# Own layer norm interleaved with the last prefix tile and the first q, k, v, in a fused attention and ternary feed-forward kernel

## The diff under test

The prefix stage's last tile (n = 31) and the first q, k, v chunks now hold the own tiles' transposes between their matmuls; VectorE and ScalarE make the own tiles' statistics, terms and evictions in the same order. Two barriers go. The first q, k, v go chunk by chunk (q, k, v of chunk 0, then of chunk 1, ...), the others tensor by tensor as before. The transposed terms lie in one tensor Sx by chunks. 96 instead of 64 half units are summed in the Gram stage, through four buffers while their space is free. The quantising begins with the second feature tile of q, k, v. The means of the weights are finished after the first q, k, v, and GpSimd's copy of x into the output starts after the last own transpose instead of after the prefix's layer norm.

```diff
+        gm_2, = lay(192512, ("gm_2", 2 * 1024, F32))
...
-        S1, S2 = lay(0, ("S1", NE * T, BF16), ("S2", NE * T, BF16))
-        xn_h, xn_l = lay(131072 + 32768, ("xn_h", 2 * 2048, BF16), ("xn_l", 2 * 2048, BF16))
-        qkv_in, qkv_hi, qkv_lo, qb, kb, q_in, q_out = lay(
-            131072, ("qkv_in", 2048, F32), ("qkv_hi", 3 * 2048, BF16), ("qkv_lo", 3 * 2048, BF16),
-            ("qb", 2048, F32), ("kb", 2048, F32), ("q_in", 2 * 2048, F32), ("q_out", 2 * 7 * 512, FP8))
+        Sx, = lay(0, ("Sx", 2 * NE * T, BF16))
+        qkv_in, hi1, hi2, lo1, lo2, qb, kb, q_in, q_out = lay(
+            131072, ("qkv_in", 2048, F32), ("hi1", 2048, BF16), ("hi2", 2048, BF16), ("lo1", 2048, BF16),
+            ("lo2", 2048, BF16), ("qb", 2048, F32), ("kb", 2048, F32), ("q_in", 2 * 2048, F32),
+            ("q_out", 2 * 7 * 512, FP8))
+        hi0, lo0 = lay(200704, ("hi0", 2048, BF16), ("lo0", 2048, BF16))
+        qkv_hi, qkv_lo = (hi0, hi1, hi2), (lo0, lo1, lo2)
+        wq0, xna = lay(65536, ("wq0", 2048, F32), ("xna", 2 * 2048, BF16))
+        xa, = lay(98304, ("xa", 4 * 2048, F32))
+        xn_h, xo = lay(172032, ("xn_h", 2048, BF16), ("xo", 3 * 2048, F32))
+        xa_l, xo_l = xa.bitcast(BF16), xo.bitcast(BF16)
...
         def third(et, k):
-            return range(12 * et + 4 * k, 12 * et + 4 * k + 4)
+            a = 3 * (et - 1) + k
+            return range(NU * a // 45, NU * (a + 1) // 45) if et > 0 else range(0)
+        def own_tile(i):
+            return (xa, (i + 3) % 4 * 2048) if i < 6 else (xo, i % 3 * 2048)
+        def own_loaded(i):
+            return (d_xa[(i + 3) % 4], 16 * (i // 4 + 1)) if i < 6 else (d_xo[i % 3], 16 * (i // 3 - 1))
+        def own_low(i):
+            buf, at = own_tile(i)
+            return (xa_l if i < 6 else xo_l), 2 * at, (16384 if i < 6 else 12288)
+        def own_high(i):
+            return xna[:, i % 2 * 2048:i % 2 * 2048 + 2048] if i < 6 else xn_h[:, :]
+        def own_columns(i, lo, k):
+            return bass.AP(Sx, i // 4 * 16384 + lo * 8192 + k * 4096 + i % 4 * 128,
+                           [[65536, 128], [512, 8], [1, 128]])
+        def own_banks(i):
+            return [pb[k] for k in ((0, 1, 2, 3) if i < 4 else (2, 3, 6, 7) if i < 12 else (3, 7, 0, 4))]
+        def gram_slot(u):
+            k = u % 4 if u < 80 else u % 2
+            count = u // 4 + 1 if u < 80 else 21 + (u - 80) // 2
+            return (gm_in, gm_2)[k // 2][:, k % 2 * 1024:k % 2 * 1024 + 1024], d_gm[k], 16 * count
+        def gram_units(p):
+            return 0 if p < 8 else 4 if p < 28 else 2 if p < 32 else 1
+        def sum_range(et):
+            return range(96 + 20 * et, min(116 + 20 * et, 384))
...
-                t, xd = i % NT, (xp_d, xm_d)[i // NT]
-                e.dma_start(out=xs[:, i % 4 * 2048:(i % 4 + 1) * 2048], in_=xd[t * 128:(t + 1) * 128, :]
+                e.dma_start(out=xs[:, i % 4 * 2048:(i % 4 + 1) * 2048], in_=xp_d[i * 128:(i + 1) * 128, :]
                             ).then_inc(d_x[i % 4], 16)
             for i in range(NT):
                 load_x(i)
-            for i in range(64):
-                if i >= 2:
-                    e.wait_ge(s_mn, i - 1)
-                e.dma_start(out=gm_in[:, i % 2 * 1024:i % 2 * 1024 + 1024],
-                            in_=wf_d[i // 2, :, i % 2 * 1024:i % 2 * 1024 + 1024]).then_inc(d_gm[i % 2], 16)
+            def load_own(i):
+                if i in (4, 5):
+                    e.wait_ge(t_tl, 2 * (i - 3))
+                elif i >= 9:
+                    e.wait_ge(t_tl, 2 * (i - 2))
+                buf, at = own_tile(i)
+                e.dma_start(out=buf[:, at:at + 2048], in_=xm_d[i * 128:(i + 1) * 128, :]
+                            ).then_inc(own_loaded(i)[0], 16)
+            for i in range(96):
+                if i >= 4:
+                    e.wait_ge(s_mn, i - 3 if i < 82 else i - 1)
+                dst, loaded, _ = gram_slot(i)
+                e.dma_start(out=dst, in_=wf_d[i // 2, :, i % 2 * 1024:i % 2 * 1024 + 1024]).then_inc(loaded, 16)
             barrier(e, 1)
...
-            barrier(e, 2)
-            for i in range(NT, 2 * NT):
-                load_x(i)
-            barrier(e, 3)
+            load_own(0)
+            e.wait_ge(s_mn, 384)
+            for i in range(1, 4):
+                load_own(i)
+            e.wait_ge(v_red, 8 * (NE - 1))
+            e.dma_start(out=wq0[:, :], in_=wq_d[0, :, :]).then_inc(d_w3, 16)
+            load_own(4)
+            load_own(5)
+            e.wait_ge(t_s2, 8 * NE)
...
-                load_w3(wdram, 0, i)
+            load_w3(wk_d, 0, 1)
+            load_own(6)
+            load_own(7)
+            load_w3(wv_d, 0, 2)
+            for i in range(8, NT):
+                load_own(i)
             for et in range(NE):
+                if et == 1:
+                    e.wait_ge(t_th, 2 * NT)
+                    e.wait_ge(t_tl, 2 * NT)
...
+            def own_transposes(i):
+                for lo in range(2):
+                    e.wait_ge((s_xh, v_xl)[lo], NT + i + 1)
+                    if i == 0 and lo == 0:
+                        e.wait_ge(v_red, 8 * (NE - 1) + 4)
+                    if i == 4:
+                        e.wait_ge((v_tl, v_red)[lo], (8, 8 * NE)[lo])
+                    if i == 12 and lo == 1:
+                        e.wait_ge(s_k3, 1)
+                        e.wait_ge(v_kv3, 1)
+                    for k in range(2):
+                        if i > 0:
+                            e.wait_ge((s_th, v_tl)[lo], 2 * (i - 1) + k + 1)
+                        if i == 12 and lo == 0:
+                            e.wait_ge((s_th, v_tl)[k], 2 * i)
+                        bank = own_banks(i)[lo * 2 + k].bitcast(BF16)
+                        low, at, _ = own_low(i)
+                        for j in range(8):
+                            if lo:
+                                col = at + k * 2048 + j * 128
+                                src = low[:, col:col + 128]
+                            else:
+                                src = own_high(i)[:, (k * 8 + j) * 128:(k * 8 + j + 1) * 128]
+                            last = e.transpose(bank[:, j * 128:(j + 1) * 128], src, id16[:, :])
+                        last.then_inc((t_th, t_tl)[lo], 1)
...
+                            if n == 2 * NE - 1 and c == 3 and i == 8:
+                                own_transposes(3)
                         last.then_inc(t_s2, 1)
-            barrier(e, 2)
+                        if n == 2 * NE - 1 and c < 3:
+                            own_transposes(c)
...
-            for wi in range(3):
-                mean_sum(wi, pb[5 + wi])
-            e.wait_ge(v_sc, 4)
-            for i in range(NT):
-                for lo in range(2):
-                    e.wait_ge((s_xh, v_xl)[lo], NT + i + 1)
-                    for k in range(2):
-                        if i >= 2:
-                            e.wait_ge((s_th, v_tl)[lo], 2 * (i - 2) + k + 1)
-                        bank = pb[i % 2 * 4 + lo * 2 + k].bitcast(BF16)
-                        for j in range(8):
-                            col = i % 2 * 2048 + (k * 8 + j) * 128
-                            last = e.transpose(bank[:, j * 128:(j + 1) * 128],
-                                               (xn_h, xn_l)[lo][:, col:col + 128], id16[:, :])
-                        last.then_inc((t_th, t_tl)[lo], 1)
-            barrier(e, 3)
-            def project3(i, c, done):
+            def project3(i, c, done, tile=None, after=None):
                 acc = pb[i % 2 * 4 + c]
                 for dt in range(NE):
-                    mv = slice(dt * T + c * 512, dt * T + c * 512 + 512)
-                    wc = slice(i % 3 * 2048 + dt * 128, i % 3 * 2048 + (dt + 1) * 128)
-                    e.matmul(acc[:, :], qkv_hi[:, wc], S1[:, mv], start=(dt == 0), stop=False)
-                    e.matmul(acc[:, :], qkv_hi[:, wc], S2[:, mv], start=False, stop=False)
-                    last = e.matmul(acc[:, :], qkv_lo[:, wc], S1[:, mv], start=False,
-                                    stop=(dt == NE - 1))
+                    m0 = c * 16384 + dt * 512
+                    hi, lo = Sx[:, m0:m0 + 512], Sx[:, m0 + 8192:m0 + 8704]
+                    wc = slice(dt * 128, (dt + 1) * 128)
+                    e.matmul(acc[:, :], qkv_hi[i % 3][:, wc], hi, start=(dt == 0), stop=False)
+                    e.matmul(acc[:, :], qkv_hi[i % 3][:, wc], lo, start=False, stop=False)
+                    last = e.matmul(acc[:, :], qkv_lo[i % 3][:, wc], hi, start=False, stop=(dt == NE - 1))
+                    if dt == after:
+                        own_transposes(tile)
                 last.then_inc(done, 1)
-            for et in range(NE):
+            for c in range(NCH):
+                e.wait_ge(s_th, 8 * (c + 1))
+                e.wait_ge(v_tl, 8 * (c + 1))
+                for w in range(3):
+                    e.wait_ge(v_split3, w + 1)
+                    if w == 2:
```

(265 more changed lines are left out.)

61 lines of the change are left out of this document (15 added, 46 removed).

## The program it belongs to

```python
xn = layernorm(x)                                  # x: (4, 4096, 2048) f32
q, k, v = xn @ Wq.T, xn @ Wk.T, xn @ Wv.T
vhat = q * cumsum(k * v, axis=seq) * denom         # denom = sqrt(2048) / 4096
attn = vhat @ Wo.T
bit(x, w) = quant_act(x) @ quant_weight(w).T       # int8 per row; ternary by mean(|w|)
ffn = bit(sigmoid(bit(xn, Wg)) * bit(xn, Wu), Wd)  # d_ff = 8192
out = x + attn + ffn
```

## The kernel as it stood

| | |
|---|---|
| time, 3 runs | 6528.62, 6787.6, 7307.13 us (median 6787.6) |
| the profiled execution | 6528.9 us, span 6527.4 us, mean granted clock 0.975 |
| cores of it | 6488.2 to 6527.4 us |
| TensorE matmuls (PE) | 6217.7 us busy, 95% of the span |
| VectorE (DVE) | 3469.2 us, 53% |
| ScalarE (ACT) | 1389.1 us, 21% |
| DMA | 1162.88 MB, mean 178 GB/s |
| largest shares of the chain that ended last | PE 79%, DMA 13% |

### One profiled run, no edit

The page is one execution under the profiler, slowest core; times in us unless marked ns, Lnnn a source line. Parts: engine busy times, 40 slices in busy tenths (PEclk is TensorE's granted clock), DMA queues, the critical chain, the costliest instruction groups (busy, mean ns, idle before and its releaser), DMA issues.

```text
span 6527.4 us, 79522 instructions; the slowest of 8 cores (6488.2 to 6527.4 us)
## 1 busy us (share of the span) xinstructions
PE 6217.7 (95%) x30601; PEld 2926.5 (45%) x30601; DVE 3469.2 (53%) x4424; ACT 1389.1 (21%) x2070; POOL 96.9 (1%) x108
## 2 busy tenths in 40 slices
PE   8989999699999999999979999999999999699998
PEld 3444544444444444444434444444444444344443
DVE  5012122877777777777742213666666666454421
ACT  4345656500000000000021101222222222212200
POOL 0000000000000000000000000000000000000000
PEclk9999999699999999999989999999999999799999
DMA  6779999476576666666564435323333322686865
GB/s 166 183 230 319 333 323 314 150 194 178 166 190 182 166 189 179 177 183 180 147 187 127 109 79 163 131 89 136 141 125 135 136 96 81 211 239 226 256 168 143
DMA packets 350179, 1162.88 MB, mean 178 GB/s; under 512 B 25456, under 2 KB 115568, under 8 KB 293744
## 3 DMA queue, kind: packets, MB, share of 16 engines
q1 hardware_dynamic: 306224, 1078.10, 53.4%
q0 software_dynamic: 14208, 50.34, 4.9%
q10 hardware_dynamic: 29376, 29.36, 1.4%
HBM read 937.50 MB, written 236.98 MB: 180 GB/s over the span
## 4 chain that ended last, share of the span: by engine, by line
PE 79%; DMA 13%; DVE 3%; ACT 2%; issue 1%; SPq 1%; another core or an unknown queue 1%; DVEq 0%; POOL 0%; ACTq 0%; POOLq 0%
PE pb L671 24%; PE pb L707 11%; PE pb L600 10%; PE pb L601 10%; PE pb L602 10%; DMA sm_in<-wf 9%; PE pb L642 3%; PE pb L643 3%; PE pb L644 3%; DMA dw<-wdc_s 1%; PE pb L532 1%; PE pb L533 1%; PE pb L534 1%; DMA gm_in<-wf 1%; ACT sm_in L1171 1%
## 5 line engine op out<-in xcount | busy, mean ns | idle before, releaser
L600 PE MATMUL pb<-S,qkv_hi 128*128 128x512 bf16 x3072 | 1165.2, 379 | 10.0 <-DVE qkv_lo L877 10.0
L601 PE MATMUL pb<-S,qkv_hi 128*128 128x512 bf16 x3072 | 1165.2, 379 | 0.0
L602 PE MATMUL pb<-S,qkv_lo 128*128 128x512 bf16 x3072 | 1165.0, 379 | 0.0
L707 PE MATMUL pb<-dw,ds 128*128 128x512 fp8e4 x3584 | 820.0, 388 | 62.9 <-DMA dw<-wdc_s 33.9
L671 PE MATMUL pb<-gate,ga 128*128 128x512 fp8e4 x3584 | 784.0, 379 | 1.2 <-ACT stage L1239 1.2
L671 PE MATMUL pb<-up,ga 128*128 128x512 fp8e4 x3584 | 784.0, 379 | 0.0
L707 PEld LDWEIGHTS pb<-dw,ds 128*128 128x128 bf16 x3584 | 351.9, 100 | 486.7 <-issue 107.0
L671 PEld LDWEIGHTS pb<-gate,ga 128*128 128x128 bf16 x3584 | 350.6, 98 | 424.3 <-issue 1.7
L671 PEld LDWEIGHTS pb<-up,ga 128*128 128x128 bf16 x3584 | 350.7, 98 | 422.8
L562 PE MATMUL pb<-uh,wt_h 128*128 128x512 bf16 (+3 forms) x1280 | 441.4, 350 | 28.2 <-DVE wt_l L780 19.0
L600 PEld LDWEIGHTS pb<-S,qkv_hi 128*128 128x128 bf16 x3072 | 300.7, 98 | 373.2 <-issue 11.3
(11 more groups left out here) (133 smaller groups left out, 6090.9 us busy)
## 6 DMA issues: line engine op xcount, KB each, us to landing
q_in<-wf SPq DMA_DIRECT2D x192, 1024.0 KB, 8.3
sm_in<-wf SPq DMA_DIRECT2D x320, 512.0 KB, 13.0
dw<-wdc_s SPq DMA_DIRECT2D x224, 512.0 KB, 4.5
h_s<-uc SPq DMA_DIRECT2D x64, 1024.0 KB, 4.0
h_in<-h_s SPq DMA_DIRECT2D x128, 512.0 KB, 6.6
gate<-wgc_s SPq DMA_DIRECT2D x16, 3584.0 KB, 16.3
up<-wuc_s SPq DMA_DIRECT2D x16, 3584.0 KB, 25.1
gm_in<-wf SPq DMA_DIRECT2D x64, 512.0 KB, 4.6
```

The costliest lines, as they stand in the source:

```text
L600: e.matmul(acc[:, :], qkv_hi[:, wc], S1[:, mv], start=(dt == 0), stop=False)
L601: e.matmul(acc[:, :], qkv_hi[:, wc], S2[:, mv], start=False, stop=False)
L602: last = e.matmul(acc[:, :], qkv_lo[:, wc], S1[:, mv], start=False, stop=(dt == NE - 1))
L707: last = e.matmul(pb[g % 3 * 2 + p][:, :], ds[:, a0:a0 + 128], dw[:, w0:w0 + 512], start=(kt == 0), stop=(kt == 31))
```

## Forecast, written ahead of the run

It took the stages around the gap as bound by TensorE, the prefix stage also filling the DMA queue. Terms: 127 - 46 - 18 + 7 + 3 = 73 us, from 6528.6 to about 6455 us, range 6415 to 6525.

## Measured

New time over old: 0.9915, so faster.

| | before | after |
|---|---|---|
| the five times, us | 6528.62, 6532.15, 6787.6, 7307.13, 7321.31 | 6474.39, 6474.44, 6476.76, 7172.13, 7178.06 |
| ratio to the kernel before | 1 | 0.9915 (95% interval 0.9887 to 0.9944) |
| profiled execution | 6528.9 us, span 6527.4 us | 6474.39 us, span 6472.9 us |
| mean granted clock, that core | 0.975 | 0.981 |
| TensorE busy | 6217.7 us | 6191.6 us |

The change made the kernel 0.85% faster, about 55 us.

What follows compares the result with a forecast made beforehand.

Steps and rivals of the forecast that it cites:

- the overlap: Between Gram stage and first q: transposes go between matmuls, removing a 127 us gap; 32 moved loads make this possible.
- The price of a transpose: Own tiles' 512 transposes between matmuls: each costs a full-clock 128-column matmul, 0.089 us, together about 46 us.
- The new waits: First q chunks: about 8 us before the first, about 3 us before each later one, 18 us in all.
- The warm start of q: At the first q matmuls: a warm start saves 3 us.
- The earlier restart: At the Gram stage's end: four buffers should take 7 us off the restart's wait of 19.0 us.
- the later copy of x stays off the path: Copy of x into the output, moved later: claimed to stay off the path, with no cost in the sum.
- the strongest way to the slower side: Interleaved chain stalls TensorE, clock falls; VectorE bounds q, k, v by 10 us a tile: 6600 us; over 2% slower 0.04.

## Looking back

### Why the prediction was right about the overlap and wrong about the copy of x

**Forecast and outcome.** The forecast was 73 us less than 6528.6 us, 6455 us. The kernel took 6474.4 to 6476.8 us, ratio 0.9915 (0.9887 to 0.9944), so about 55 us less. The direction held. That the total came as near as it did was luck: gains that were larger than forecast or not forecast at all, some 32 us, stood against a stall of 40 us and some 11 us of low clock that were not forecast either.

**The main cause of the measured gain: the own tiles' transposes left a stage of their own.** Between the last prefix matmul and the first q lay 127.6 us of low clock and idle time; after the change 8.2 us. This was the forecast's step, and it held. It also held that the overlap needs the 32 loads of the weights' sums moved into the Gram stage: with these put back alone, own tile 0 was loaded at 1103 us instead of 1055, TensorE waited 39.2 us behind it, and the kernel was as slow as before (ratio 1.0002, 0.9986 to 1.0018), the stall described below included.

**The price of a transpose was too high.** The forecast took 0.089 us each, 46 us for 512, by dividing a window of 5 us in the Gram stage by its 56 matmuls. But only 15 of these had 128 columns, and they followed one another every 0.055 us; the other 41 had 256 columns and took 0.109 us each. Two of the window's groups, and the 32 transposes of one own tile in the chain after the change:

```profile
L534 PE MATMUL pb<-xh,xl 128*128 128x256 bf16 x14 | 3.8, 273 | 0.0
L534 PE MATMUL pb<-xh,xl 128*128 128x128 bf16 x5 | 0.9, 219 | 0.0
...
1139.79 1.79 PE pb L650 x32
```

That is 0.056 us each, 28.7 us for 512: 17 us better than forecast. "TensorE: Matmul & The Clock Gate" of the Trainium skill (Part 1, "Wait — 56ns, not 53.3ns?") gives 55.6 ns from start to start at full clock for 128 columns. The trace agrees with it; worked out from it, as an estimate, the term would have been 28.5 us.

**The new waits came out right in sum, not one by one.** Forecast were about 8 us before the first q chunk and about 3 us before each of three later ones, 18 us in all. Measured were 7.9 us before the first chunk, 4.2 us before each of the next two and none before the fourth, and 2.2 us for the split of Wv, which was not forecast: 18.5 us.

**The warm start of q did not come.** The forecast gave 3 us for it. But q begins after the wait of 7.9 us, and from 1131.6 to 1137.5 us the granted clock was 0.52, as it was 0.53 at the start of q before (1262.3 to 1267.2 us); so the term is nothing. TensorE started at the low level again after both waits of 4.2 us, at 0.43 instead of 0.216 us a matmul, which cost some 5 us more.

**The earlier restart was mis-sized, and for a missing reason.** Forecast 7 us from four buffers for the sums' loads; the prefix stage began 14 us earlier (411.2 to 397.0 us, medians of eight cores). With two buffers and the 64 half units of before, but without the copy in the Gram stage, it began at 403.2 us; so some 8 us came from the copy's leaving, and 6 from the buffers. With the copy put back beside the four buffers it began at 414.2 us, later than before the change, and with the copy left out altogether at 396.5 us: in this stage the faster schedule of sums did not pay beside the copy. Besides, waits for reductions within the prefix stage fell from 15.2 to 7.1 us on core 1; the forecast had no term for this, and its cause was not tested.

**The step that failed: "the later copy of x stays off the path".** The forecast put GpSimd's copy of x into the output at no cost and gave no reason. Nothing near the copy waits for it, but the forecast did not ask what it runs beside. It now starts at 1262.9 us, beside the loads of the weights' tiles for q, k, v, which go one at a time through a single buffer: a 1 MB load of Wk then took 49.9 us and the next of Wv 38.5, against about 10 us before. In VectorE's program the scales of the weights stood behind the splits of both, and it idled 50.1 and 27.3 us for the loads; TensorE, which in this kernel waits for the scales before it overwrites the banks of the weights' sums, stood still for 40.0 us. Three runs show each link. With the copy left out the wait was gone and the stretch of q, k, v went from 2069 to 2028 us (kernel ratio 0.987, 0.9828 to 0.9913). With the copy back in the Gram stage the wait was gone as well (0.9884, 0.9841 to 0.9926). Both intervals overlap that of the changed kernel, so here the waits and the stretch are the evidence. With the copy kept and only the scales moved ahead of the first of the two splits, the loads stayed slow (48.9 us on core 5) and the wait was gone too, but for up to 8.8 us of a later wait: one execution took 6437.7 us, against 6465.3 to 6467.2 us for the changed kernel on the same chip. So both conditions are needed, and taking away either removes the 40 us wait.

"DMA: Bandwidth & Descriptors" of the Trainium skill (Queues, rings and completion order) says that each engine takes turns between the queues it has work for, a packet at a time. The trace fits that: the loads took up to five times as long, but they landed while the copy was still running. No run here shows the turns themselves.

**The sum, redone.** From the forecast's 73 us: 17 more (transposes), 7 more (restart), 8 more (waits for reductions), 3 less (no warm start), 5 less (low clock after the two waits of 4.2 us), 40 less (stall) and 3 less (low clock after it) give 54 us; about 55 were measured.

**What I feared came only in part.** One half of the strongest way to the slower side was that the interleaved chain stalls TensorE and its clock falls. It did, but only with the 18.5 us of waits and some 5 us of low clock above. The other half was a VectorE that bounds q, k, v, with 192 units quantised in 15 tiles instead of 16, and this did not come. From 1400 to 3100 us TensorE was busy all 1700 us; VectorE was busy 1398.7 us of them, 82%.

### What to carry to other kernels

When a bulk copy is moved, look at the loads in its new neighbourhood, and most of all at single-buffered ones: ask which engine waits for them in order, and what small result stands behind them in that engine's program. A result that another engine needs belongs ahead of a wait for a load that it does not need; moving these few instructions took the 40 us wait away and left at most 8.8 us of a later one on the four cores read. And an overlap needs its inputs early: here the interleaving, its stall included, gained nothing without the shift of 16.8 MB of loads out of the prefix stage, whose DMA share was 0.99, into the Gram stage.

### What the runs showed of the hardware that was not expected

- Transposes of 128 columns between long matmuls run at 0.056 us each at full clock. In the own stage before, groups of 16 took 1.86 us where the clock was low and 1.05 us where it was full, and the 512 were busy for 56.5 us on core 1, 0.110 us each, at a mean granted clock near 0.6. So interleaving halved their price besides hiding the waits.
- In the stretch from the first q to the end of the stall, TensorE's idle gaps of 4.2, 7.9 and 40.0 us were each followed by 11 to 14 matmuls of 512 columns at 0.43 us (granted clock 0.52); after its gap of 2.2 us the matmuls ran at full clock (1.00) from the first.
- Beside a copy from DRAM to DRAM in parts of 2 MB, two in flight, each landing in a median of 26.5 us, a 1 MB load on another queue took 49.9 us instead of about 10 us.
- The same copy in the Gram stage cost 17 us with four buffers for the sums (397.0 to 414.2 us) and 8 us with two (403.2 to 411.2 us). That its price depends on how densely the stage around it loads would fit this, but was not tested.
